# Graph attention: the guard's sum reads the upper halves of the f32 exponentials, in place of a second exponential

### What is the reference?

```python
normed = _layernorm(hidden, g1, b1)
q, k, v = ...                                   # (B, heads, N, 32) each
logits = jnp.einsum('bhnd,bhmd->bhnm', q, k) / math.sqrt(Hd)
logits = logits + (2.0 * adj - 1.0)
weights = jax.nn.softmax(logits, axis=-1)
weights = weights * (0.25 + 0.75 * adj)
weights = weights / jnp.maximum(weights.sum(axis=-1, keepdims=True), 1e-06)
attended = jnp.einsum('bhnm,bhmd->bhnd', weights, v)
hidden = hidden + attended @ Wo + bo
h2 = _layernorm(hidden, g2, b2)
return hidden + jax.nn.gelu(h2 @ Wf1 + bf1, approximate=False) @ Wf2 + bf2
```

### What was edited?

The second exponential and its buffers go. The guard's sum takes as its weights the upper 16 bits of each f32 exponential, read as bf16 through a view with a step of two elements. These bits are the value cut off, not rounded; the ones column becomes 2^-20, and the mixing weights are scaled by a factor that makes up for the unit and the mean of the cut (it cancels in the quotient). The buffer of an exponential is now free only when the mixing two graphs back is done, and TensorE's waits on the second exponential become waits on the first, or go.

```diff
+    GUARD_UNIT = 2.0 ** -20
+    CUT = 2.0 ** -9 / math.log(2.0)
+    KEEP = GUARD_UNIT / GUARD / (1.0 + CUT)
...
-        scratch = sb("scratch", [P, 7 * W1])
+        scratch = sb("scratch", [P, 6 * W1])
...
-        e_guard = [halves[:, (4 + p) * W1:(5 + p) * W1].bitcast(BF16) for p in range(2)]
+        e_cut = [e32[p].bitcast(BF16).rearrange("p (k two) -> p k two", two=2)[:, :, 1] for p in range(2)]
...
             def exponent(b, s):
                 act.wait_ge(logit_done, b + 1)
                 if not (isinstance(b, int) and b < 2):
-                    act.wait_ge(p_ready, b - 1)
+                    act.wait_ge(mixed_done, b - 1)
                 act.activation(e32[s], logit[:, :], ACT.Exp, scale=EXP_SCALE).then_inc(exp_ready, 1)
-
-            def guard(b, s):
-                if not (isinstance(b, int) and b < 2):
-                    act.wait_ge(mixed_done, b - 1)
-                act.activation(e_guard[s], logit[:, :], ACT.Exp, bias=log_guard[:, :], scale=EXP_SCALE)\
-                    .then_inc(guard_ready, 1)
...
-                    guard(b, j % 2)
...
                 if not (isinstance(b, int) and b == 0):
-                    pe.wait_ge(guard_ready, b)
+                    pe.wait_ge(exp_ready, b)
...
-                pe.wait_ge(guard_ready, b + 1)
                 pe.wait_ge(p_lo_ready, b + 1)
...
                 for h in range(H):
-                    mm = pe.matmul(mixed[:, h * VW + HD + 1:(h + 1) * VW], e_guard[s][:, h * P:(h + 1) * P],
+                    mm = pe.matmul(mixed[:, h * VW + HD + 1:(h + 1) * VW], e_cut[s][:, h * P:(h + 1) * P],
                                    ones_col[:, 0:1], start=True, stop=True)
...
-            pe.wait_ge(guard_ready, B)
+            pe.wait_ge(exp_ready, B)
...
-            dve.memset(ones_col[:, :], 1.0)
+            dve.memset(ones_col[:, :], GUARD_UNIT)
```

More of the change, by code:

```diff
@@ L88, in gnn_layer @@
         ones_col = sb("ones_col", [P, 2], BF16)
-        log_guard = sb("log_guard", [P, 1])
         minus_one = sb("minus_one", [P, U])
@@ L121, in gnn_layer @@
         W1 = H * P
-        scratch = sb("scratch", [P, 7 * W1])
+        scratch = sb("scratch", [P, 6 * W1])
         e32 = [scratch[:, p * W1:(p + 1) * W1] for p in range(2)]
         p32 = [scratch[:, (2 + p) * W1:(3 + p) * W1] for p in range(2)]
-        halves = scratch[:, 4 * W1:7 * W1].bitcast(F16)
+        halves = scratch[:, 4 * W1:6 * W1].bitcast(F16)
         p_hi = [halves[:, p * W1:(p + 1) * W1] for p in range(2)]
         p_lo = [halves[:, (2 + p) * W1:(3 + p) * W1] for p in range(2)]
-        e_guard = [halves[:, (4 + p) * W1:(5 + p) * W1].bitcast(BF16) for p in range(2)]
+        e_cut = [e32[p].bitcast(BF16).rearrange("p (k two) -> p k two", two=2)[:, :, 1] for p in range(2)]
         raw = scratch[:, 0:4 * DC * D].rearrange("p (w c n) -> p w c n", w=4, c=DC)
@@ L203, in gnn_layer @@
         p_lo_ready = sem("p_lo_ready")
-        guard_ready = sem("guard_ready")
         mixed_done = sem("mixed_done")
@@ L463, in adjacency_parts @@
                 act.activation(adjT_hi[:, :], adjT[:, :], ACT.Copy)
-                act.activation(mix[:, :], adjT[:, :], ACT.Identity, bias=quarter[:, :], scale=0.75)\
+                act.activation(mix[:, :], adjT[:, :], ACT.Identity, bias=quarter[:, :], scale=0.75 * KEEP)\
                     .then_inc(mix_ready, 1)
@@ L884, in _ @@
         def _(dve):
-            dve.memset(quarter[:, :], 0.25)
-            dve.memset(log_guard[:, :], math.log(GUARD))
-            dve.memset(ones_col[:, :], 1.0)
+            dve.memset(quarter[:, :], 0.25 * KEEP)
+            dve.memset(ones_col[:, :], GUARD_UNIT)
             for p in range(2):
```

### What does the profiler show before the change?

The page is one execution under the profiler, slowest core; times in us unless marked ns, Lnnn a source line. Parts: engine busy times, 40 slices in busy tenths (PEclk is TensorE's granted clock), DMA queues, the critical chain, the costliest instruction groups (busy, mean ns, idle before and its releaser), DMA issues.

```text
span 773.1 us, 20489 instructions
## 1 busy us (share of the span) xinstructions
PE 735.4 (95%) x7612; PEld 541.9 (70%) x7612; DVE 570.2 (74%) x1038; ACT 556.3 (72%) x830; POOL 291.5 (38%) x250
## 2 busy tenths in 40 slices
PE   5789999999999999999997999999999999999998
PEld 4557778778787788777886566666666666666665
DVE  4678988998989998899997775665655566555532
ACT  4678898889988899888996865555566656655543
POOL 1435556745466454764555132222221121122200
PEclk9789999999999999999999999999999999999999
DMA  8443343333433334333330022222122121122220
GB/s 237 108 109 80 102 114 93 97 85 95 119 88 96 86 96 122 81 96 88 76 84 2 2 56 54 54 54 53 42 54 53 42 54 44 37 54 54 54 55 27
DMA packets 93533, 57.98 MB, mean 75 GB/s; under 512 B 41664, under 2 KB 93248, under 8 KB 93504
## 3 DMA queue, kind: packets, MB, share of 16 engines
q1 hardware_dynamic: 92416, 56.54, 28.4%
q10 hardware_dynamic: 1088, 1.05, 0.4%
HBM read 16.13 MB, written 8.39 MB: 32 GB/s over the span
## 4 chain that ended last, share of the span: by engine, by line
PE 81%; DVE 8%; ACT 5%; issue 4%; DMA 1%; DVEq 1%; SPq 0%; ACTq 0%
PE front L648 16%; PE rough L648 10%; PE back L843 10%; PE mixed L843 7%; PE logit L648 6%; PE back L648 6%; PE mixed L648 5%; PE logit L727 4%; PE logit L723 3%; PE rough L705 3%; PE logit L718 3%; DVE bn L901 3%; PE back L758 2%; PE front L655 2%; PE mixed L747 1%
## 5 line engine op out<-in xcount | busy, mean ns | idle before, releaser
L1124 DVE TENSOR_TENSOR stack<-stack 128x512 f16<-128x512 f32 x128 | 88.2, 691 | 75.1 <-ACT stack L598 73.4
L387 POOL TENSOR_TENSOR scratch<-scratch 128x1024 f16<-128x1024 f32 x48 | 102.2, 2130 | 60.0 <-ACT scratch L505 59.3
L994 DVE TENSOR_TENSOR scratch<-scratch,weight 128x1024 f32<-128x1024 f32 x64 | 82.2, 1285 | 34.6 <-ACT scratch L516 30.7
L439 ACT ACTIVATE nrm<-hid,offset,rstd 128x256 f32 (+1 forms) x128 | 69.5, 592 | 48.3 <-POOL offset L362 48.3
L595 ACT ACTIVATE stack<-rough,bias_folded 128x512 f32<-128x512 f32 x64 | 43.8, 684 | 83.7 <-PE rough L648 83.7
L843 PE MATMUL mixed<-wf_hi,stack 128*128 128x256 f16 x512 | 89.0, 273 | 0.8
L843 PE MATMUL back<-wf_hi,stack 128*128 128x256 f16 x512 | 86.5, 273 | 0.0
L356 POOL TENSOR_TENSOR minus_mean<-mv,minus_one 128x4 f32<-128x4 f32 x32 | 6.3, 198 | 210.7 <-DVE mv L907 210.7
L505 ACT ACTIVATE scratch<-scratch 128x1024 f16<-128x1024 f32 x64 | 67.5, 1055 | 24.3 <-DVE scratch L994 24.3
L598 ACT ACTIVATE stack<-stack 128x512 f16<-128x512 f32 x128 | 80.6, 630 | 4.1
L516 ACT ACTIVATE scratch<-logit 128x1024 f32<-128x1024 f32 x64 | 65.5, 1024 | 22.4 <-PE logit L727 22.3
(11 more groups left out here) (137 smaller groups left out, 2076.4 us busy)
## 6 DMA issues: line engine op xcount, KB each, us to landing
stack<-qT SPq DMA_DIRECT2D x192, 64.0 KB, 2.0
stack<-kT SPq DMA_DIRECT2D x192, 64.0 KB, 2.0
hid<-in_x SPq DMA_DIRECT2D x16, 512.0 KB, 3.5
out<-hid SPq DMA_DIRECT2D x32, 256.0 KB, 2.1
adj_sb<-in_adj SPq DMA_DIRECT2D x16, 256.0 KB, 3.1
scratch<-in_L_gnn_Wf SPq DMA_DIRECT2D x2, 1024.0 KB, 8.4
scratch<-in_L_gnn_Wq ACTq DMA_DIRECT2D x1, 256.0 KB, 4.2
scratch<-in_L_gnn_Wk ACTq DMA_DIRECT2D x1, 256.0 KB, 6.1
```

Of the source, the lines that this page charges most:

```text
L387: pool.tensor_tensor(p_lo[j % 2], p32[j % 2], p_hi[j % 2], ALU.subtract).then_inc(p_lo_ready, 1)
L439: ins = act.activation(nrm[:, j, :], hid[:, bass.ds(u * U + j, 1), :].rearrange("p a n -> p (a n)"), ACT.Identity, bias=offset[:, j:j + 1] ...
L994: dve.tensor_tensor(p32[j % 2].rearrange("p (h q) -> p h q", q=P), e32[j % 2].rearrange("p (h q) -> p h q", q=P), graph(weight[par], j), A ...
L1124: dve.tensor_tensor(h_lo[:, f, :], h32[:, f % 4, :], h_hi[:, f, :], ALU.subtract)\
```

### How long did it take before?

| | us | share of the span |
|---|---|---|
| profiled execution, its own time | 774.95 | |
| span of its trace | 773.1 | |
| TensorE (PE) busy | 735.4 | 95% |
| VectorE (DVE) busy | 570.2 | 74% |
| ScalarE (ACT) busy | 556.3 | 72% |
| GpSimd (POOL) busy | 291.5 | 38% |

### What was predicted before the run?

TensorE was taken to set the pace, busy 292.15 of 300 us, so ScalarE's savings count only where TensorE waits. 774.6 - 1.6 = 773.0 us, range 770.0 to 778.0.

### Did it help?

Change in run time: +1.0%.

The changed kernel took 783.15 us (median of four runs, 782.79 to 784.78), the kernel before beside it 775.32 us (774.56 to 776.57). The ratio is 1.0104, with a 95% interval of 1.0082 to 1.0125: slower by about 8 us. The span of the profiled execution went from 773.1 to 781.1 us.

A forecast was written before the change was run, and what follows sets the result against it.

The forecast's parts named there:

- ScalarE's 70 us: 64 removed exponentials of 1.10 us each, about 70 us of ScalarE's time, most of it expected off the path.
- the gap before the mixing of the third graph: TensorE's repeated 0.64 us gap before mixing, sixteen in all; at most 16 x 0.1 = 1.6 us counted as recoverable.
- the new wait: The exponential waits for the mixing two graphs back, which precedes logits it already waits for on TensorE: 0 us.
- the f16 copy of the same graph: ScalarE's 16-bit copy of weighted values needs VectorE's weighting anyway; ending earlier, it moves VectorE's subtraction at most about 0.1 us.
- the strongest way to the slower side: Strided weights slow TensorE's eight one-column products from 0.19 to 0.45 us per graph: 16.6 us more, time 791 us.

### Why was the prediction wrong?

**The main cause.** The change made the kernel 8 us slower (783.15 against 775.32 us) because the removed exponential had kept two multiplications apart. In the last graph of each unit, ScalarE ran it between the first exponential and the small exponential that GpSimd waits for. Without it GpSimd's multiplication of 128x512 starts before VectorE's of 128x1024, and VectorE's takes 1.91 us instead of 1.21. Exchanging those two steps of ScalarE in the kernel before, with nothing else of the change, gave 783.87 us. Holding GpSimd back in the changed kernel gave 776.03 us, and putting a useless exponential there in one graph of four gave 773.75 us.

**Right: ScalarE's 70 us are off the path.** The prediction said that the second exponential runs beside VectorE's weighting, so that most of its time buys nothing. It did: from 100 to 400 us ScalarE's work fell by 49 us, and its waits before the f16 copy rose, though part of that rise is the late multiplication itself. The lists of waits show it, before and then after (total, times, longest):

```profile
ACT scratch L505 <- DVE scratch L994: 18.3, 24, 1.3
```

```profile
ACT scratch L508 <- DVE scratch L988: 54.0, 48, 3.0
```

**Right in size, and too small to matter: the gap before the mixing of the third graph.** The prediction allowed at most 0.1 us per unit, as VectorE works back to back before it. The listed gap went from 0.64 to about 0.52 us (6.3 us in 12 waits).

**Right: the new wait costs nothing.** The prediction put the exponential's wait for the mixing two graphs back at 0 us. The changed kernel's list names only TensorE's logits as what the exponential waited for from 100 to 400 us, 8.5 us in 24 waits (11.4 us in 24 before).

**Wrong: which of ScalarE's results come earlier.** The prediction followed the f16 copy of the same graph and asked only whether TensorE would wait less. It did not follow the other work behind the removed step in ScalarE's order, and so its sum had no term for it. `rest_exp`, the small exponential that GpSimd waits for, came about 1 us earlier, and GpSimd's list of waits names it, before and after, as what releases the multiplication in all 12 units of that stretch. An earlier release of an engine that is off the path counted as nothing; it was not free, because GpSimd and VectorE then ran into each other in the opposite order. Before, the collision was already there, but GpSimd lost it (1.82 us instead of 1.27), and TensorE did not wait for that: GpSimd's subtraction behind it ended at 313.00 us (310.87 + 2.13), and the mixing that needs it started at 313.42 us without a listed gap.

**Wrong: the strongest way to the slower side.** The prediction named slower loading of strided weights and priced it at 16.6 us. The eight products took 0.19 us before and after, and with the strided reads in place the kernel took 776.03 us with GpSimd held back and 773.75 us with the useless exponential, against 774.98 us for the kernel before. They cost nothing that these runs can show. The Trainium skill, page "TensorE: Matmul & The Clock Gate", section "Weight-path perf modes — Fast Weight Load (FWL) and DoubleRow", says that the fast load takes its chunks of columns packed or strided; the unchanged 0.19 us agrees.

**How 0.70 us becomes 0.53 us per unit.** VectorE works through its program in order, so all behind the longer multiplication is late. The weighting of the next unit's first graph starts 4.09 us after that unit's first logits (321.10 - 317.01) instead of 3.38 us (315.02 - 311.64). On TensorE this makes two new gaps: before the mixing of the last graph and before that of the next unit's first. The timeline of TensorE in the changed kernel has both, where the kernel before lists none:

```profile
319.20 0.19 PE L644 MATMUL mixed<-v_hi,scratch 128*128 128x33 f16 x1 [0.25 <-POOL scratch L390]
...
326.02 0.18 PE L644 MATMUL mixed<-v_hi,scratch 128*128 128x33 f16 x1 [0.17 <-issue]
```

The idle time in brackets counts from the modelled end of the matmul before, so it is less than what a step grew. By the starts of TensorE's instructions in the two traces, the stretches with these two mixings grow by about 0.42 and 0.18 us, and the stretch with the third graph's mixing shrinks by 0.08 us: together 0.52 us per unit.

The collision by itself costs more than that. Two pairs of first logits, one unit apart, show it: first the kernel before with the two steps of ScalarE exchanged, then the changed kernel with the useless exponential.

```profile
317.92 0.38 PE L718 MATMUL logit<-two_ident,adj_hi 128*128 128x512 f16 x1
...
343.00 0.38 PE L718 MATMUL logit<-two_ident,adj_hi 128*128 128x512 f16 x1
```

```profile
317.13 0.38 PE L719 MATMUL logit<-two_ident,adj_hi 128*128 128x512 f16 x1
...
341.36 0.38 PE L719 MATMUL logit<-two_ident,adj_hi 128*128 128x512 f16 x1
```

The exchange alone lengthened VectorE's multiplication by 0.67 us (1.88 against 1.21) and a unit by the same 0.67 us (25.08 against 24.41). With the useless exponential the multiplication is back at 1.21 us, and a unit takes 24.23 us: 0.71 us less than in the changed kernel, and 0.18 us less than before any change. So about all of the 0.70 us reaches TensorE, and the rest of the change gives about 0.18 us per unit back. Over 16 units that gain would be about 3 us, an estimate from these two unit times; the measured time with the useless exponential (773.75 against 774.98 us) is not clear of noise.

The lag of the changed kernel behind the kernel before, read at the start of the weighting of each unit's last graph, is 0.36 us in the first unit (64.11 against 63.75), 1.76 us in the fourth, 7.40 us in the fifteenth and 8.29 us in the last. From the second unit to the fifteenth it grows by 0.44 to 0.53 us in each, which is 7.0 us of the 8.0 us between the two profiled spans. With GpSimd held back in the changed kernel the lag is 1.2 us at the first weighting of all (47.74 against 46.53) and 1.66 us in the fifteenth unit, so nearly all that this run still lost arose in the first units. The kernel before with only the two steps exchanged, second exponential kept, begins as late (47.77), and the runs do not settle why.

### What carries over to other kernels?

When a step leaves an engine's queue, list everything behind it in that queue, not only its own consumers: each of those results is released earlier, on whichever engine waits for it. For each of them look at what the other engines do in that time, GpSimd and VectorE above all, and compare the length of the same instruction alone and overlapped. An accidental delay can be load-bearing; if it is, replace it by an explicit wait on the event that it stood for. Then look at what the wait moves in its turn: holding GpSimd back here brought its later addition further into the next multiplication (1.57 us against 1.38), and a unit took 24.41 us, where the useless exponential, which left that addition where it was, took 24.23 us.

### What did the runs show of the hardware?

Which of the two multiplications started first decided which was stretched. GpSimd's of 128x512 took 1.27 us when it started first and 1.82 us when it started 0.53 us after VectorE's. VectorE's of 128x1024 took 1.21 us when first, and 1.91 us and 1.88 us when it started 0.45 and 0.48 us after GpSimd's. In each case the second one ended 1.09 to 1.14 us after the first, close to what it takes alone: they took turns and did not share. The multiplication of a unit's first graph shows the same against GpSimd's addition to `hid`: it took 1.38 us when the addition ended 0.30 us after its start and 1.57 us when it ended 0.50 us after, and ended 1.08 and 1.07 us behind it. The Trainium skill, page "SBUF — State Buffer", section "SBUF: two separate sides", describes this: a VectorE instruction with two SBUF inputs contends with a GpSimd instruction that reads SBUF, and the one that starts later blocks for the whole of the other. The traces agree but for about 0.1 us of overlap (1.09 us against 1.21 alone, 1.14 against 1.27). Both inputs of VectorE's multiplication here lie in SBUF. Its row maximum, which reads PSUM, kept a mean of 1.21 us in all five traces, with either order.
